# First weights loaded straight into the exponentials' buffer, x in four transfers, the ones by one transfer

**Trace summary.** How to read it: one execution, slowest core, us unless ns; L and a number is a source line. 1 busy time by engine, 2 the same in 40 slices (tenths; PEclk the granted TensorE clock), 3 DMA queues, 4 the chain that set the end, 5 groups by cost and what they waited for, 6 DMA issues and landing times.

```text
span 1406.9 us, 27070 instructions
## 1 busy us (share of the span) xinstructions
PE 1342.9 (95%) x9758; PEld 781.8 (56%) x9758; DVE 1124.1 (80%) x3530; ACT 904.5 (64%) x1761; POOL 366.2 (26%) x329
## 2 busy tenths in 40 slices
PE   3799999989999999999999999999999999999997
PEld 2666555556446555655655655656644655555443
DVE  7898887888887898679978779588897878976851
ACT  2726767555775867577566585765677587656764
POOL 4633425022021403046350054502202140301000
PEclk9699999999999999999999999999999999999999
DMA  7440030220304021330301404004040402121000
GB/s 235 89 91 1 2 91 18 46 68 2 92 2 99 2 66 42 78 98 1 91 2 41 119 1 92 17 1 106 3 91 3 99 2 58 35 64 45 17 2 30
DMA packets 47364, 71.82 MB, mean 51 GB/s; under 512 B 7904, under 2 KB 19968, under 8 KB 47232
## 3 DMA queue, kind: packets, MB, share of 16 engines
q1 hardware_dynamic: 47232, 70.10, 20.1%
HBM read 14.51 MB, written 6.59 MB: 15 GB/s over the span
## 4 chain that ended last, share of the span: by engine, by line
PE 82%; DVE 12%; ACT 3%; issue 2%; DMA 1%; ACTq 0%; DVEq 0%
PE WB L1257 22%; PE O L1407 18%; PE WB L1364 18%; PE WB L1385 15%; PE WB L1388 4%; ACT PT L949 2%; DVE WB L1193 2%; PE WB L1415 2%; DVE mxa L1198 1%; PE WB L1284 1%; PE WB L1423 1%; DVE suffix L1123 1%; PE WB L1328 1%; DVE xn L1065 1%; DMA QS<-nmT 1%
## 5 line engine op out<-in xcount | busy, mean ns | idle before, releaser
L949 ACT ACTIVATE PT<-WB 128x512 f32<-128x512 f32 (+1 forms) x1216 | 616.7, 593 | 246.9 <-PE WB L1388 165.0
L1193 DVE CUSTOM_DVE_ANT_0 WB<-WB,negmask 128x128 f32<-128x128 f32 (+3 forms) x1024 | 472.9, 520 | 84.0 <-PE WB L1364 82.5
L1385 PE MATMUL WB<-QS,KS 99*128 99x512 bf16 (+3 forms) x1536 | 404.8, 330 | 13.4 <-ACT PT L949 2.9
L1364 PE MATMUL WB<-KS,QS 96*128 96x512 bf16 (+3 forms) x1536 | 356.2, 328 | 7.8 <-DVE mxa L1193 3.4
L1198 DVE TENSOR_REDUCE mxa<-WB 128x1 f32<-128x512 f32 x512 | 327.2, 683 | 41.8 <-PE WB L1364 40.5
L1407 PE MATMUL O<-PT,Vaug 128*17 128x512 f32 (+3 forms) x3072 | 286.0, 490 | 1.2 <-ACT PT L949 0.8
L1385 PEld LDWEIGHTS WB<-QS,KS 99*128 99x128 bf16 x1536 | 147.1, 98 | 145.6 <-ACT PT L949 42.0
L1364 PEld LDWEIGHTS WB<-KS,QS 96*128 96x128 bf16 x1536 | 123.7, 98 | 174.5 <-issue 49.6
L1388 PE MATMUL WB<-ident,negmask 128*128 128x128 bf16 x1024 | 197.2, 224 | 0.0
L1407 PEld LDWEIGHTS O<-PT,Vaug 128*17 128x17 f32 x3072 | 70.7, 97 | 152.3 <-issue 105.5
L798 POOL TENSOR_TENSOR proj<-proj,parts 128x512 f32<-128x512 f32 x60 | 69.9, 1169 | 216.3 <-ACT parts L915 216.3
(11 more groups left out here) (160 smaller groups left out, 1517.5 us busy)
## 6 DMA issues: line engine op xcount, KB each, us to landing
QS<-parts SPq DMA_DIRECT2D x96, 256.0 KB, 4.5
KS<-parts SPq DMA_DIRECT2D x96, 256.0 KB, 4.7
x<-in_x SPq DMA_DIRECT2D x4, 1024.0 KB, 5.6
out<-x SPq DMA_DIRECT2D x8, 512.0 KB, 3.2
W_q<-raw_q SPq DMA_DIRECT2D x4, 256.0 KB, 2.6
W_k<-raw_k SPq DMA_DIRECT2D x4, 256.0 KB, 2.9
w_o<-in_w_o SPq DMA_DIRECT2D x4, 256.0 KB, 2.8
W_v<-raw_v SPq DMA_DIRECT2D x4, 256.0 KB, 3.6
```

Source lines behind the costliest of these rows:

```text
L949: act.activation(PT[:, q % PT_SLOTS, j:j + n, 0:wd], src, ACT.Exp, scale=float(SCALE[STAGES[k][1]])).then_inc(exp_done.sem, 1)
L1193: ins = dve.tensor_tensor_reduce(s, s, negmask[:, BANK - wd:BANK], 1.0, -BIG, ALU.add, ALU.max, dst)
L1364: mm = pe.matmul(bank[:, q * wd:(q + 1) * wd], QS[0:KR, h + qb * P:h + (qb + 1) * P], KS[0:KR, h + seg * BANK:h + seg * BANK + wd], start= ...
L1385: mm = pe.matmul(bank[:, i * wd:(i + 1) * wd], KS[0:KM, h + kb * P:h + (kb + 1) * P], QS[0:KM, h + q0:h + q0 + wd], start=True, stop=not cut)
```

**Timings so far.**

| what | value |
|---|---|
| time, median of 3 | 1407.84 us (1406.69 to 1410.6) |
| time of the profiled execution | 1408.6 us |
| its span | 1406.9 us |
| TensorE busy | 1342.9 us (95%) |
| VectorE busy | 1124.1 us (80%) |
| ScalarE busy | 904.5 us (64%) |
| GpSimd busy | 366.2 us (26%) |
| mean granted TensorE clock | 0.983 |

**Reference program.**

```python
xn = _layernorm(x)
x = x + _L0_attn_ref(xn, Wq, bq, Wk, bk, Wv, bv, Wo, bo) + _L0_ffn_ref(xn, Wr, U, V, attr, Wa)
xn = _layernorm(x)
x = x + _L1_attn_ref(xn, ...) + _L1_ffn_ref(xn, ...)

def _L0_ffn_ref(h, Wr, U, V, attr, Wa):
    sc = jnp.einsum('bth,sh->bts', h, Wr)
    _, idx = jax.lax.top_k(sc, 2)
    m = jax.nn.one_hot(idx, 32, dtype=sc.dtype).sum(axis=-2)
    g = jax.nn.softmax(sc, axis=-1) * m
    g = g / (g.sum(axis=-1, keepdims=True) + 1e-08)
    out = jnp.einsum('bts,btsr,srh->bth', g, jnp.einsum('bth,shr->btsr', h, U), V)
    return out * (0.9 + 0.2 * (g @ sigmoid(attr @ Wa[0]))[..., None])
```

**Modification.** There are four parts. The first stage's weights go from the input straight into slots 1 and 2 of PT, the exponentials' buffer, and are split from there; those for q and k are split on GpSimd, not VectorE. The exponential that first writes slot 1 waits for the last of the splits. The copies to the DRAM area for later stages are issued later. The first x comes in four transfers, each with a semaphore of its own. The sixteen ScalarE operations that wrote ones under the keys become a memset of one head's columns and one transfer that spreads them. The host lays the weights out in the order of SBUF, so that every transfer has long runs. The plan's jobs and costs follow, and the first stage's biases on GpSimd are put after its cuts into parts.

```diff
-    job("sp", ("stash", 0), 1500, 0.5, [], 5000.0)
-    job("sp", ("weights", 0), 3000, 1.0, [("sp", ("load", 0))], 7000.0)
-    job("sp", ("stash", 1), 5000, 1.5, [("sp", ("weights", 0))], 9000.0)
-    job("sp", ("weights", 1), 6000, 2.0, [("sp", ("weights", 0))], 9000.0)
-    job("sp", ("stash", 2), 700, 66e3, [("dve", ("fold",))], 4000.0)
+    for i in range(4):
+        job("sp", ("piece", i), 450, 0.1 * i, [("sp", ("piece", i - 1))] * (i > 0), 2500.0)
+    first_two = [("sp", ("bring", 0, n)) for n in "qk"]
+    job("sp", ("weights", 0), 3000, 1.0, first_two, 5000.0)
+    job("sp", ("keys",), 450, 1.2, [("sp", ("weights", 0))], 4000.0)
+    job("sp", ("weights", 1), 3500, 2.0, [("sp", ("bring", 0, n)) for n in "vru"], 7000.0)
+    job("sp", ("stash", 0), 4500, 40e3, [("sp", ("weights", 1))], 9000.0)
+    job("sp", ("stash", 1), 700, 66e3, [("dve", ("fold",))], 4000.0)
...
-    for h in range(HEADS):
-        job("act", ("ones", h), 1050, 50e3 + 3e3 * h, [("act", ("second", 0, 3))] + [("act", ("ones", h - 1))] * (h > 0))
...
-                e = "dve" if k == 0 and n in "qk" else "pool"
+                e = "pool"
...
-            job("pool", ("bias", k, i), 1200, at(0.3 + 0.04 * i), [("dve", ("norm", k, i))]
+            job("pool", ("bias", k, i), 1200, at(0.3 + 0.04 * i), [("dve", ("norm", k, i))] + [("pool", ("third", 0, 3))] * (k == 0)
...
+                free += [("pool", ("halve", 0, i)) for i in "vru"] * (ordinal == PV_FIRST[1])
...
+        weights_room = PT[:, 1:3, :, :].rearrange("p s h q -> p (s h q)")
+        ROOM_AT = {"q": 0, "k": 512, "v": 1024, "r": 1536, "u": 2048}
...
             first, rest = term(n, 0), term(n, 1)
+            whole = rest.bitcast(F32)
+            if k == 0:
+                whole = weights_room[:, ROOM_AT[n]:ROOM_AT[n] + SIZE[n]]
+                whole = whole.rearrange("p (c s) -> p c s", c=KC) if n == "r" else whole
             halves[which] += 1
-            eng.tensor_copy(first, rest.bitcast(F32)).then_inc(rounded[which], 1)
+            eng.tensor_copy(first, whole).then_inc(rounded[which], 1)
             eng.wait_ge(rounded[which], halves[which])
-            eng.tensor_tensor(rest, rest.bitcast(F32), first.bitcast(F32), ALU.subtract).then_inc(halved[region(n)].sem, 1)
+            eng.tensor_tensor(rest, whole, first.bitcast(F32), ALU.subtract).then_inc(halved[region(n)].sem, 1)
...
+                for n in ("q1", "k1", "v1", "q0", "k0", "v0", "u0"):
+                    sp.dma_start(raw[n], a["w_u" if n == "u0" else "w_" + n]).then_inc(stashed[0], 16)
...
                 if k == 0:
-                    part = 0 if n in "qk" else 1
-                    sp.wait_ge(stashed[part], (32, 96)[part])
+                    src = a["w_" + n if n in "ru" else f"w_{n}0"]
+                    sp.dma_start(weights_room[:, ROOM_AT[n]:ROOM_AT[n] + SIZE[n]], src).then_inc(brought[n].sem, 16)
+                    return
...
+            def load_piece(i):
+                b = STAGES[0][0]
+                sp.dma_start(x[:, 0, 2 * i:2 * i + 2, :], a["x"][b:b + 1, 2 * i * P:2 * (i + 1) * P].rearrange("o (n p) d -> p (o n) d", p=P)).then_inc(x_piece[i], 16)
+
+            def spread_keys():
+                sp.wait_ge(key_row, 1)
+                rows = KS[KR:KM, :].rearrange("p (h t) -> p h t", h=HEADS)
+                sp.dma_start(rows[:, 1:HEADS, :], rows[:, 0, :].unsqueeze(1).broadcast_to([KM - KR, HEADS - 1, T])).then_inc(keys_in, 16)
...
-            def ones_below_keys(h):
-                if h == 0:
-                    act.wait_ge(w_in["qk"], W_IN["qk"])
-                act.activation(KS[KR:KM, h * T:(h + 1) * T], cos[KR:KM, :], ACT.Exp, scale=0.0).then_inc(keys_ok, 1)
...
+                if s == PV_FIRST[1]:
+                    for name in ("v", "r", "u"):
+                        act.wait_ge(*halved[name].upto(0, 1))
...
+            dve.memset(KS[KR:KM, 0:T], 1.0).then_inc(key_row, 1)
             dve.memset(O[:, :], 0.0).then_inc(o_zero, 1)
...
+    rows = lambda w: w.reshape(KC, P, -1).transpose(1, 0, 2).reshape(P, -1)
...
-        "w_q0": i["L0_attn_Wq"][cols].T, "w_k0": i["L0_attn_Wk"][cols].T,
+        "w_q0": rows(i["L0_attn_Wq"][cols].T), "w_k0": rows(i["L0_attn_Wk"][cols].T),
```

More of the change, by code:

```diff
@@ L140, in halved @@
         at = k - k % 2
-        return [("dve" if at == 0 and n in "qk" else "pool", ("halve", at, n)) for n in names if at == 0 or n != "r"]
+        return [("pool", ("halve", at, n)) for n in names if at == 0 or n != "r"]
     for k, (b, l) in enumerate(STAGES):
@@ L151, in plan @@
         old = k - 2
-        if l == 0:
+        if l == 0 and k:
             job("sp", ("load", k), 600, at(0) + 3.0 * k, [("sp", ("store", old, h)) for h in range(2)] if old >= 0 else
-                [("sp", ("weights", 1))] * k, 6500.0)
+                [("sp", ("weights", 1))], 6500.0)
         for i in range(4):
-            src = [("sp", ("load", k))] if l == 0 else [("dve", ("wo", old, i))]
+            src = [("sp", ("load", k) if k else ("piece", i))] if l == 0 else [("dve", ("wo", old, i))]
             job("dve", ("stats", k, i), 655, at(0.01 * i), src)
@@ L179, in plan @@
                         "u": [("ffn", k - 1, 3)], "f": [("hU", k - 1, NT - 1)]}[n] if k else []
-                stash = ("stash", 0 if k == 0 and n in "qk" else 2 if n == "f" else 1)
                 due = at(0.02) if n in "qk" else at(0.1)
-                job("sp", ("bring", k, n), 700, due, [("sp", stash)] + [("pe", u) for u in used], 4500.0)
-                e = "dve" if k == 0 and n in "qk" else "pool"
+                src = [("sp", ("stash", int(n == "f")))] if k else [("sp", ("piece", 3) if n in "qk" else ("keys",))]
+                job("sp", ("bring", k, n), 450, 0.5 if k == 0 and n in "qk" else 1.5 if k == 0 else due, src + [("pe", u) for u in used], 4500.0)
+                e = "pool"
                 job(e, ("halve", k, n), (2400 if e == "pool" else 1100) * (2 if n == "u" else 1) * (0.4 if n == "r" else 1), due, [("sp", ("bring", k, n))])
         for i in range(4):
-            job("pool", ("bias", k, i), 1200, at(0.3 + 0.04 * i), [("dve", ("norm", k, i))]
+            job("pool", ("bias", k, i), 1200, at(0.3 + 0.04 * i), [("dve", ("norm", k, i))] + [("pool", ("third", 0, 3))] * (k == 0)
                 + ([("dve", ("fold",))] if l else [("sp", ("weights", 1))]))
@@ L290, in plan @@
                 job("pe", ("st", k, g, u), mm(n * w, 1) + 60 * n * (kb >= 4 * half), due, [("sp", ("send", k, g))] + free
-                    + ([("act", ("ones", (g + 1) * GH - 1))] if k == 0 and u == 0 else []), PE_LAG)
+                    + ([("sp", ("keys",))] if k == 0 and u == 0 else []), PE_LAG)
                 v = PVS.index((half, kb))
@@ L545, in build @@
         raw = {n: nc.dram_tensor("raw_" + n, (P, SIZE[n[0]]), F32, kind="Internal").ap()
-               for n in ("q0", "k0", "v0", "u0", "r0", "q1", "k1", "v1", "f1")}
+               for n in ("q0", "k0", "v0", "u0", "q1", "k1", "v1", "f1")}
         cos = sb("cos", [P, T])
@@ L565, in build @@
         w_in = {n: sem("w_in_" + n) for n in ("first", "qk", "rest")}
-        const_ok, pool_c, ones_ok, keys_ok = sem("const_ok"), sem("pool_c"), sem("ones_ok"), sem("keys_ok")
+        const_ok, pool_c, ones_ok = sem("const_ok"), sem("pool_c"), sem("ones_ok")
         awb_ok, wmx, wmx_all, folded = sem("awb_ok"), sem("wmx"), sem("wmx_all"), sem("folded")
@@ L581, in build @@
         halved = {n: Signal(sem("halved_" + n)) for n in ("q", "k", "v", "r", "u")}
-        stashed = [sem(f"stashed{i}") for i in range(3)]
+        stashed = [sem(f"stashed{i}") for i in range(2)]
+        x_piece = [sem(f"x_piece{i}") for i in range(4)]
+        key_row, keys_in = sem("key_row"), sem("keys_in")
         o_in = Signal(sem("o_in"), step=16)
@@ L643, in loads_before @@
         def loads_before(k):
-            return sum(1 for j in range(k % 2, k, 2) if STAGES[j][1] == 0)
+            return sum(1 for j in range(k % 2, k, 2) if j and STAGES[j][1] == 0)
         def stores_before(k):
@@ L659, in stash @@
             def stash(part):
-                if part == 2:
+                if part == 1:
                     sp.wait_ge(folded, 1)
-                    sp.dma_start(raw["f1"], f1.rearrange("p c n -> p (c n)")).then_inc(stashed[2], 16)
+                    sp.dma_start(raw["f1"], f1.rearrange("p c n -> p (c n)")).then_inc(stashed[1], 16)
                     return
-                for n in (("q0", "k0"), ("v0", "r0", "u0", "q1", "k1", "v1"))[part]:
-                    src = a["w_" + n[0] if n[0] in "ru" else "w_" + n]
-                    sp.dma_start(raw[n].rearrange("p (c n) -> p c n", c=KC), src.rearrange("(c p) n -> p c n", p=P)).then_inc(stashed[part], 16)
+                for n in ("q1", "k1", "v1", "q0", "k0", "v0", "u0"):
+                    sp.dma_start(raw[n], a["w_u" if n == "u0" else "w_" + n]).then_inc(stashed[0], 16)
             def bring(k, n):
@@ L670, in bring @@
                 if k == 0:
-                    part = 0 if n in "qk" else 1
```

(36 more changed lines are left out.)

**Outcome.** Change in run time: +0.51%.

The changed kernel is slower: 1417.25 us in the median of 12 runs (1413.62 to 1422.12) against 1409.69 (1406.69 to 1414.42) for the kernel before in its 12 runs, a ratio of 1.0051 with a 95% interval of 1.0036 to 1.0066. The profiled execution has a span of 1417.7 us where that of before had 1406.9.

What follows compares the result with a forecast made beforehand. The prediction took the kernel as bound by TensorE, busy 1342.9 of 1406.9 us. It summed 3 us from the start and 4 us from the gap and clock, about 7 us in all, to 1401 us, range 1394.5 to 1407.

Steps and rivals of the forecast that it cites:

- an earlier start: Before the first exponentials: x in pieces and splits taken off VectorE release TensorE sooner, counted as 3 us.
- a closed gap and a higher clock: First stage's value weights: part of TensorE's wait closes and the clock may stay up, counted as 4 us of 15.
- the biases come after: First stage on GpSimd: v, r and u land without the DRAM detour, biases follow; part of the gap closes.
- The four pieces: Arrival of the first x: in four pieces, most of the statistics can overlap the stream, about 2 us.
- The charge of 1 to 2 us for the contention: At the start: GpSimd's arithmetic beside the splits stretches small VectorE operations and can take back 1 to 2 us.
- The 2.2 us of splits taken off VectorE: Between the first normalisations: the two splits for q and k move from VectorE to GpSimd, 2.2 us.
- 2 to 4 us: Start chain up to the rotations on VectorE: these follow as before, so 2 to 4 us of gain remain.
- The gap of 8.28 us: Value weights: TensorE waits 8.28 us because GpSimd splits W_v only at 34.41 us; part of it closes.
- The prediction's reason for caution, a full VectorE: From 40 to 50 us: VectorE, busy 9.74 of 10 us, caps a released TensorE; of 15 us 4 count.
- The way named for the other side: GpSimd's splits and weight dumps delay projections by the start's gain, new order costs TensorE 5 us later: 1413 us; slower 0.08.

**Why the prediction was wrong.**

The prediction was 1401 us, 3 us of it from an earlier start and 4 from a closed gap and a higher clock; measured were 1417.25 us and a ratio of 1.0051 (1.0036 to 1.0066).

**The main cause is the place of four bias additions on GpSimd.** The change puts the first stage's biases behind the cuts of q and k, and there they run from 47.41 to 53.1 us, beside the router chain on VectorE, the operations that turn the router's scores into the gates of the experts. Five of its operations that took 2.27 us then take 7.13, and the operations behind them, beside the rotation that follows the biases on GpSimd, 1.1 to 1.5 us instead of 0.2 to 0.4; the chain ends at 67.2 us instead of 62.5, although it began 7.5 us earlier. With only the biases moved back ahead of the cuts, the changed kernel took 1412.12 us, a ratio of 1.0009 (0.9995 to 1.0024) to before, instead of 1.0051, and the five operations took 3.31 us. The mirror fits: the kernel before, its transfers untouched, run in the changed kernel's order, took a ratio of 1.0041 (1.0026 to 1.0056) and showed 7.12 us for the same five operations. By itself it does not tell the biases from the rest of that order; the kernel that moves only them does.

**The failed step: "the biases come after", counted as a help.** The prediction read the biases as what holds up the split of W_v, and booked their move as part of a gain. It had seen the stretching (a small operation of 2.33 us beside GpSimd) and charged 1 to 2 us for it beside the splits of q and k only. It did not ask beside what the biases would land: for the router chain its sum holds nothing, and five operations alone measured 4.9 us more. The gaps of GpSimd ahead of 26 us would have taken them: in the kernel with the biases early they run from 21.48 to 26.5 us, when VectorE mostly reads PSUM, and its operations keep their times.

**The start: 3 us expected, none gained.** The four pieces were to give 2 us on the statistics and gave 0.4 (end at 8.62 us against 9.02), because the last piece lands no earlier than the whole did. The charge of 1 to 2 us for the contention was right in size: three operations of 8 columns ahead of the first normalisation took 0.63, 0.52 and 1.11 us instead of 0.17 each, 1.75 us in all, and the first normalisation came at 12.58 us against 11.22. The 2.2 us of splits taken off VectorE bought 0.4 us there (5.91 us from the first to the fourth normalisation instead of 6.27), since they had mostly filled waits between a normalisation and its transposes: without them VectorE waits 1.27 and 0.61 us at those places. On top of that the new order puts the first projection behind all four groups of transposes, at 20.0 us against 17.1. That the rotations would follow "2 to 4 us" earlier was wrong by sign: the first came at 22.78 us against 20.05. With the old order kept, the first projection was at 17.2 us.

**The gap of 8.28 us: closed in part, and no gain measured.** In the changed kernel the wait ahead of the router's first product is 4.65 us and the clock from 40 to 50 us is 0.69 instead of 0.50. The prediction took 4 us from that, and in this kernel the stretched routing buried it: the first exponential came at 113.91 us against 106.20. With the splits of v, r and u moved right behind those of q and k, in the old order, the gap was gone and an 8.0 us wait for the stack transfers of q and k stood in its place. The first exponential then came at 102.61 us, 3.6 us earlier than before, so the size of the term was nearly right for that point; but over all runs the ratio was 0.9997 (0.998 to 1.0014), and that interval leaves open whether some of it lasted. The prediction's reason for caution, a full VectorE, fits: in that kernel VectorE was busy for 9.60 of the 10 us from 40 to 50, and the chain of waits ran over it and not over the stack transfers. That the change did not bring the splits that early itself is the plan's doing: it put the split of W_v at 30.79 us, although its data had been there since about 16 us.

**The transfers themselves are not what costs.** All of them, with the splits of q and k on GpSimd, in the order of the kernel before gave 1.0003 (0.9988 to 1.0018). The way named for the other side spoke of splits and dumps that delay the projections, and of a new order that costs TensorE in later stages, at 1413 us. The order did cost, but for the most part by one placement in the first stage.

**From the first stage to the whole time.** The place of the biases is worth 3.7 us at the first exponential (113.91 against 110.21). At a transpose of negated maxima in the middle of the program, the same one in every kernel, the changed kernel is at 577.79 us, with the biases early at 574.03 and before at 573.00, so nearly the same, 3.8 us, stands between the first two. The other 4.0 us by which the first exponential of the kernel with the biases early is late (110.21 against 106.20) have shrunk to 1.0 there. Behind it the changed kernel loses more: near 864 us it is 8.2 us behind the one with the biases early (874.61 against 866.43). In between its granted clock is lower, 0.93 against 0.97 from 600 to 700 us and 0.97 against 1.00 from 800 to 900 us. Of the 8.8 us between the spans of these two executions 3.4 were idle time of TensorE (65.4 against 62.0) and 5.4 busy time at a lower clock. Nor is that a trait of the profiled executions alone: the mean granted clock over all runs is 0.977 in the changed kernel and 0.978 in the kernel before run in its order, the two with the late biases, but 0.980 with the biases early and 0.980 in the kernel before in that series. The executions of one kernel differ in the same way: spans of the changed one went from 1411.9 us at 0.982 to 1420.4 at 0.972. In the first 100 us the windows show lower clocks after stretches in which TensorE waited, as 0.67 from 60 to 70 us after 3.72 busy us in the ten before. Why the clock is lower so much later was not tested.

Left open as well is the remaining 0.0009 of the kernel with the early biases, if there is one (0.9995 to 1.0024); the order of the first projection and the splits on GpSimd are candidates, and no run separates them.

**What to carry to other kernels.**

When work moves to or on GpSimd, look up what VectorE does at the place where it lands: here a chain of short operations ran at GpSimd's pace there, 1.4 us each instead of 0.45. A wait that is closed is not yet time that is gained: here a gap of 8 us was closed, one of 8 us opened behind it, the first exponential came 3.6 us earlier, and the time of the kernel did not change measurably. Where a scheduler plans the whole program, run the new code in the old order and the old code in the new order; the two together tell the edit from its reordering.

**What the runs showed that was not expected.**

Four transfers of 256 KB instead of one of 1024 KB let the first statistics start at 3.55 us and not 6.31, but the last piece came no sooner: the last pair's statistics started at 7.87 us here, and 6.18 and 6.36 us is where the last four started in the kernels with the old order and with the early biases. So the arrival of the same transfers differed by over 1 us between these executions.

Who waits depends on who came first. The two-input operation at 44.54 us kept its 0.41 us and GpSimd's beside it took 1.54 instead of 1.27; the operations behind it, which came second, took 1.25 to 1.47.

The sixteen writes of ones look like what kept ScalarE from the second half's rotation, and with it GpSimd from VectorE's chain, in the kernel before:

```profile
56.67 1.16 POOL L798 TENSOR_TENSOR proj<-proj,parts 128x512 f32<-128x512 f32 x1 [7.26 <-ACT parts L915]
```

They were not. With the new transfers in the old order, where ScalarE writes no ones, GpSimd was idle for as long at the same place:

```profile
56.60 1.15 POOL L1067 TENSOR_TENSOR proj<-proj,parts 128x512 f32<-128x512 f32 x1 [7.25 <-ACT parts L1179]
```

and the five operations of the routing took 2.26 us. With the ones on ScalarE but in the changed kernel's order they took 7.12 us. It is the order of the jobs that kept the first part of the chain free of GpSimd.
